# Second values ahead of keys times values, and the transfers of k and q on other triggers

## The edit

On TensorE the second values of `a` are issued ahead of keys times values of `f`; on VectorE the second division comes ahead of the state sums in the same way. SyncE issues the transfers of k once the first values are done (before: both), and those of q of the same unit once the second are done (before: in the next step, once the first half of the scores was done). Its other transfers of a step are issued once all scores are done.

```diff
             for g in steps:
-                if g.f is not None:
-
-                    ck.wait("logits_ready", g.f - 1, 4, 4)
-                    if g.a is not None:
-                        ck.wait("scores_ready", g.a, 8, 4)
-                    set_beside(g.f, 1)
+                if g.a is not None:
+
+                    ck.wait("scores_ready", g.a, 8, 8)
...
                 if g.p is not None:
 
                     ck.wait("logits_ready", g.p - 1, 4, 4)
-                    if g.a is not None:
-                        ck.wait("attended", g.a, 2, 2)
-                    set_beside(g.p, 0)
+                    for j in range(2):
+                        if g.a is not None:
+                            ck.wait("attended", g.a, 2, j + 1)
+                        set_beside(g.p, j)
...
                     hidden(g.b, 1, g.pieces[1])
+                if g.a is not None:
+                    attend_values(g.a, 1)
                 if g.f is not None:
                     keys_values(g.f)
-                if g.a is not None:
-                    attend_values(g.a, 1)
                 if g.b is not None:
                     hidden(g.b, 2, g.pieces[2])
...
+                if g.a is not None:
+                    divide(g.a, 1)
                 if g.f is not None:
                     add_states(g.f)
-                if g.a is not None:
-                    divide(g.a, 1)
```

## What the kernel has to compute

```python
q, k, v = proj(Wq[l], bq[l]), proj(Wk[l], bk[l]), proj(Wv[l], bv[l])
Qp, Kp = _favor_phi(q, omega[l]), _favor_phi(k, omega[l])   # exp(+-u - |x|^2/2)
kv = jnp.einsum('bhclm,bhcld->bhcmd', Kc, Vc)               # per chunk
kv_pre = jnp.cumsum(kv, axis=2) - kv
scores = jnp.where(mask, jnp.einsum('bhcim,bhcjm->bhcij', Qc, Kc), 0.0)
num = jnp.einsum('bhcij,bhcjd->bhcid', scores, Vc) + jnp.einsum('bhcim,bhcmd->bhcid', Qc, kv_pre)
den = scores.sum(-1) + jnp.einsum('bhcim,bhcm->bhci', Qc, ks_pre)
a = (num / (den[..., None] + ATT_EPS)) @ Wo[l] + bo[l]
h1 = _layer_norm(out + a, g1[l], be1[l])
y = relu(h1 @ W1[l] + bf1[l]) @ W2[l] + bf2[l]
out = _layer_norm(h1 + y, g2[l], be2[l])
# result: x + out after six layers + int8 product of the normalised x
```

## The kernel as it stood

| | |
|---|---|
| median of 3 runs | 2485.48 us (2478.27 to 2496.95) |
| profiled execution | 2504.4 us, span 2502.6 us |
| TensorE matmul busy | 2209.3 us (88%) |
| VectorE busy | 1719.8 us (69%) |
| ScalarE busy | 1213.4 us (48%) |
| GpSimd busy | 951.9 us (38%) |
| mean granted TensorE clock | 0.957 |
| pairs from qk, from sq: us to landing | 4.0, 4.4 (128 KB each, x384) |

### Its profile

How to read it: one execution, slowest core, us unless ns; L and a number is a source line. 1 busy time by engine, 2 the same in 40 slices (tenths; PEclk the granted TensorE clock), 3 DMA queues, 4 the chain that set the end, 5 groups by cost and what they waited for, 6 DMA issues and landing times.

```text
span 2502.6 us, 135613 instructions
## 1 busy us (share of the span) xinstructions
PE 2209.3 (88%) x60744; PEld 1752.3 (70%) x60744; DVE 1719.8 (69%) x5549; ACT 1213.4 (48%) x2033; POOL 951.9 (38%) x1025
## 2 busy tenths in 40 slices
PE   4788899898988988999899989898989988988896
PEld 3666676676777776777777767676777776777776
DVE  2567686677777766777777667677777767666664
ACT  2444555455454545455454545454545454443542
POOL 3355654242424242434242424242424242222324
PEclk8899999999999999999999999999999999999999
DMA  6333232232323242324324223233223322324340
GB/s 108 49 55 61 50 59 44 47 72 43 57 46 54 44 75 37 63 39 60 51 49 76 43 48 52 46 54 69 50 47 52 51 48 50 71 56 76 55 79 28
DMA packets 114259, 138.35 MB, mean 55 GB/s; under 512 B 15248, under 2 KB 62992, under 8 KB 113680
## 3 DMA queue, kind: packets, MB, share of 16 engines
q1 hardware_dynamic: 113680, 129.67, 29.9%
HBM read 20.56 MB, written 8.39 MB: 12 GB/s over the span
## 4 chain that ended last, share of the span: by engine, by line
PE 80%; issue 10%; DVE 6%; POOL 3%; DMA 1%; SPq 0%; ACT 0%; POOLq 0%; DVEq 0%; ACTq 0%
PE G L338 22%; PE G L474 12%; PE B L435 9%; PE X L393 8%; PE B L424 5%; PE G L367 4%; PE X L360 4%; PE G L375 4%; PE G L459 3%; PE G L452 3%; DVE pw L677 3%; PE G L408 3%; PE G L445 1%; DVE z L669 1%; POOL x_tok L880 1%
## 5 line engine op out<-in xcount | busy, mean ns | idle before, releaser
L677 DVE TENSOR_TENSOR pw<-X,cst 128x512 f32<-128x512 f32 x768 | 476.5, 679 | 99.3 <-PE X L393 98.3
L559 ACT ACTIVATE qk<-G,vec 128x512 f32<-128x512 f32 x192 | 132.0, 687 | 784.6 <-PE G L338 779.4
L586 ACT ACTIVATE relu<-G,vec 128x512 f32<-128x512 f32 x384 | 263.8, 687 | 398.5 <-PE G L338 379.0
L338 PE MATMUL G<-h_dim,w 128*128 128x256 f32 (+1 forms) x1378 | 437.6, 465 | 0.9 <-ACT h_dim L616 0.9
L435 PE MATMUL B<-vbd,pw 128*32 128x18 f32 x24576 | 273.1, 189 | 183.8 <-issue 183.8
L880 POOL TENSOR_TENSOR x_tok<-z,r 128x512 f32<-128x512 f32 x96 | 123.6, 1287 | 765.6 <-DVE z L669 765.6
L435 PEld LDWEIGHTS B<-vbd,pw 128*32 128x32 f32 x24576 | 252.9, 113 | 192.7 <-issue 192.5
L474 PE MATMUL G<-w,relu 128*128 128x128 f32 x3072 | 384.0, 278 | 0.9 <-ACT relu L586 0.8
L474 PEld LDWEIGHTS G<-w,relu 128*128 128x128 f32 x3072 | 357.8, 192 | 17.3 <-issue 16.2
L338 PEld LDWEIGHTS G<-h_dim,w 128*128 128x128 f32 x1378 | 280.4, 217 | 70.8 <-issue 25.4
L393 PE MATMUL X<-qm,kf 32*64 32x128 f32 x12288 | 258.5, 281 | 48.1 <-issue 28.2
(11 more groups left out here) (69 smaller groups left out, 3393.3 us busy)
## 6 DMA issues: line engine op xcount, KB each, us to landing
pairs<-qk SPq DMA_DIRECT2D x384, 128.0 KB, 4.0
pairs<-sq SPq DMA_DIRECT2D x384, 128.0 KB, 4.4
xin<-in_x SPq DMA_DIRECT2D x16, 256.0 KB, 4.1
xe<-in_x SPq DMA_DIRECT2D x16, 256.0 KB, 4.9
result<-res SPq DMA_DIRECT2D x16, 256.0 KB, 4.6
xin<-result SPq DMA_DIRECT2D x16, 256.0 KB, 5.0
result<-x_tok SPq DMA_DIRECT2D x16, 256.0 KB, 5.0
w<-in_W SPq DMA_DIRECT2D x12, 256.0 KB, 5.0
```

Of the source, the lines that this page charges most:

```text
L338: last = mm(to[:, k * n:(k + 1) * n], coef, src[:, k * n:(k + 1) * n], start=True, stop=True)
L586: act.activation(relu[:, k, :], bank_of[("h0", "h1", "h2", "h3")[k], b][:, :], ACT.Relu, bias=vec[:, b // NB, V_BF1 + k:V_BF1 + k + 1]).th ...
L677: v.tensor_tensor(pw[:, m, row, :].rearrange("p (a t) -> p a t", a=8), X[:, row, :].rearrange("p (a t) -> p a t", a=8), cst[:, C_CAUSAL:C_ ...
```

## Forecast, written ahead of the run

It took TensorE to set the end, with 80% of the chain and issue another 10%. Saving 56 us on q's transfers and adding 25 us gave 2485 - 56 + 25, about 2455 us; it predicted 2460 us, range 2395 to 2545.

## On the chip

The edit saved 2.8% of the run time.

The changed kernel took 2418.14 us (median of 4 runs, 2405.09 to 2423.1), the kernel before 2485.12 us beside it: ratio 0.9717, 95% interval 0.9663 to 0.9772. The medians of the changed kernel on the two chips differ by 1 us, those of the kernel before by 27 us, so the gain is 67 us on one chip and 41 us on the other.

A forecast was written before the change was run, and what follows sets the result against it.

The forecast's parts named there:

- two main steps: Swapping TensorE's matmul order alone moves neither sum; moving q's transfers away from scores and logits removes about 56 us.
- The stop stays, now late in the values; the swap alone moves neither sum: TensorE's second values: the 183.8 us of issue stops remain, now ahead of keys times values; reordering alone gains nothing.
- q's transfers cost 56 us beside the scores and the logits: Second scores: 28.2 us of issue stops; logits: 18.2 us of issue, 9.3 us of waits for sq; all should go.
- I take back 15 us for stops that reappear under k's transfers: From first values to keys times values: k's 4 us landings meet other work there, costing 15 us.
- way to the slow side: k's transfers lengthen the 2.3 us stop by 0.8 us in 85 steps (68 us); slower by over 1%: chance 0.27.
- 10 us for the state sums: VectorE's state sums start one run of values later; the attention result's transpose needs their bank: 10 us more.

## Review

### Why the prediction was right in its direction and range, and wrong in its two main steps

It forecast 2460 us (2395 to 2545) and faster as the likeliest; 2418 us was measured. The gain came from where it expected none, and the new transfer times, from which it expected the gain, cost time. That the range held is luck: it put the order of the matmuls at nothing, which alone took 114 us off, and the new transfer times at some 40 us of gain, which alone added 75 us.

**The main cause.** In the kernel before, TensorE's wait for the stored v stood as an instruction of its own ahead of keys times values. While it was unfulfilled, the fetch of TensorE's next 256 instructions didn't start: in 75 of 95 steps it began about 1.1 us behind the v store, and TensorE, which ran dry 94 short matmuls later, stood still for about 2.3 us, 183.8 us in all, with the clock at half speed behind many of these stops. The swap put 128 short matmuls that don't wait for v ahead of that wait, so the fetch starts before v is stored. The numbers that show it: with nothing changed in the kernel before but the order of this wait and the one for the stored keys (the bank's wait, a second one for the same v, left out), it took 2353.11 us against 2454.52 us (ratio 0.9616), and with the full change but v's wait put ahead of the second values as an instruction of its own, 2551.54 us (ratio 1.043 to before) instead of 2417 us.

The Trainium skill, "Runtime: NRT & Kernel Launch", section "Instruction fetch mechanics", says that instructions are refilled in 16 KiB blocks of 256, and that each sequencer drives its own DMA queue for it, with markers at block boundaries. The trace agrees on the block: 480 packets of 16 KB. No trace here shows a marker. In the kernel before, v's wait stands about 65 of TensorE's instructions behind the place where one block ends and 191 ahead of the next, and it holds the packet for that next one; by what mechanism stays open. The same section calls the cost mostly hidden; here it isn't, with 183.8 us of stops, and the measurement decides.

**"The stop stays, now late in the values; the swap alone moves neither sum": wrong.** The prediction saw that the stop falls a fixed number of short matmuls behind the hidden products, and that TensorE runs the same instructions. The place was right: the stop now falls 95 matmuls into the second values. Its length was not: 1.09 us in the median instead of 2.29 us. The prediction did not ask what the stop waits for. With the swap alone the kernel took 2343.39 us against 2457.55 us, with stops in the values of 36.3 us in place of 183.8.

**"q's transfers cost 56 us beside the scores and the logits": wrong.** The order of before with the new transfer times alone took 2532.69 us, 3.3% slower. With the swap alone, q's transfers stayed beside the scores, and the scores' stops still fell from 28.2 to 6.2 us (5.7 us with the full change). These stops too fall where a block of instructions ends. With two waits exchanged or 32 instructions put in front they grew to about 50 us, with the same transfers; what sets their size isn't shown. The logits' 27.5 us (18.2 of issue and 9.3 of waits for sq) fell only to 20.4 us with the full change.

**"I take back 15 us for stops that reappear under k's transfers": right in kind, too small.** k's transfers run now while the instruction packet is fetched. In the steps with a stop TensorE goes on 2.99 us behind the packet's start with the full change, 2.41 us with the swap alone; the packet itself takes 1.70 and 1.01 us. Stops in the values are 104.1 us with the full change and 36.3 us with the swap alone: 68 us, of 74 us between the two times (2417.09 and 2343.39 us, on two chips whose before differs by 0.3 us). The prediction's way to the slow side, a stop that k's transfers lengthen, was therefore real; it was covered by what the swap gave.

**"10 us for the state sums": right in kind.** PE waits 20.3 us for them ahead of the transposed attention and 8.1 us ahead of two other products (5.1 and 3.0), where before there was no such wait.

**The sum.** Stops in the values 83.5 us less, wide products 59.8 us less by the clock, stops in the scores 22.5 us less; against that 22.8 us more of waits for the masked scores, 28.4 us for the state sums and 14.4 us of stops in the state products: 100 us less, where the span fell by 89 us between the two traces. The profiled execution of before was a long one: the medians are 67 us apart, on the second chip 41 us. The prediction had no term for the clock.

### What to carry to other kernels

When an unrolled TensorE program shows "issue" stops that recur at one place with the DMA engines idle, count instructions: if the stops keep one remainder modulo 256 and a packet of the instruction queue starts 2 to 4 us before each ends, the engine waits for code, and the question is what held that packet. Where two waits stand ahead of a matmul, write the one that is fulfilled last so that it rides on the matmul (here: first), and let the one long fulfilled be the instruction of its own; here that exchange alone gave 3.8%. And before reading a few per cent as the gain of a reordering, put some instructions in front of the old kernel: 32 useless ones gave 3.3% here.

### What the runs showed of the hardware that was not expected

- A pause of 2.2 to 2.3 us for instructions can cost more than itself: behind the one read the granted clock was 0.61 and then 0.50, and the changed kernel's wide products took 60 us less. In the trace of before, 44 of the 76 pauses of 2 us or more had the clock fall during them or within 2.5 us behind them, and 44 of its 52 stretches at the lower level began so. In the 3.4 us behind a pause of 1.55 us the clock stayed at 1.00, and with the shorter pauses of the changed kernel half-clock time was 69 us instead of 216 us.
- At the stops in the values, from the start of the 16 KB packet to the next matmul it took 2.4 us in the median without k's transfers in flight (the swap alone), 3.0 us with them (the full change).
- With v's wait moved ahead of the second values, riding, and with one more instruction in each step, the full change was 6% slower; the two kernels are level for the first 51 units (1272.6 and 1274.1 us), and all of the loss comes in the other 45, with 33 stops of 2.4 us in keys times values, where block boundaries had drifted to. No run has the drift without the moved wait.
- Open: how the unfulfilled wait holds the packet; why in 20 of the 95 steps of before the packet got through ahead of the wait, and what makes a packet start 0.6 us ahead of the v store in some steps and 2.2 us in others once v's wait rides.
